# A graph layer on one core: six count banks of a chunk among the products in front, tables of 26 or 24 pairs, key words widened on ScalarE

### Which function is being tuned?

```python
msg = x[src] + edge_attr                       # (206250, 128)
agg = segment_sum(msg, dst, num_segments=6250)
h = relu(agg @ W1 + b1) @ W2 + b2
h = (h - mean(h)) * rsqrt(var(h) + EPS) * ln_w + ln_b     # over all of h
sub = h - gn_ms * mean(h, axis=0)
h = gelu(sub * rsqrt(mean(sub ** 2, axis=0) + EPS) * gn_w + gn_b) + x
out = layernorm(x + h)
```

### What does the change do?

- `AHEAD` goes from 4 to 6: banks 0 to 5 of the next chunk are counted among the products, so 19 are left in the stage between. The places move with it: the bursts stand behind banks 8, 12, 16, 20 and 24, the last of them behind the last bank.
- The batches have 26, 24, 26, 24 and 26 pairs (125 and one pad at the end) in place of 25 and a pad each; a bank may draw on two of them. The fourth batch of a chunk is made ahead of the addition of the chunk before.
- The keys: VectorE splits the words with three integer operations (`split_words`), ScalarE converts them (`widen_words`), VectorE joins them with one addition (`join_keys`). The check that counts covering edges moves from VectorE to two ScalarE operations (`count_cover`).
- ScalarE copies the turned keys behind bank 20 and not behind the last bank.
- `place` has one buffer in place of two; `iota_f` becomes a view of the bf16 `value_row`; some scratch tiles go.

```diff
-AHEAD = 4
-AHEAD_AT = (26, 31, 36, 41)
-HALVES_AT = (5, 9, 13, 17, 21)
-SUMS_AT = ({10: 0, 18: 1}, {6: 2, 14: 3})
-TURNS_AT = ({15: 0, 23: 1}, {11: 2, 19: 3})
+EDGES_OF = (0, 26, 50, 76, 100, 126)
+LAST_BANK = (6, 10, 16, 20, 25)
+AHEAD = 6
+AHEAD_AT = (22, 27, 32, 37, 42, 47)
+HALVES_AT = (8, 12, 16, 20, 24)
+SUMS_AT = ({13: 0, 21: 1}, {9: 2, 17: 3})
+TURNS_AT = ({16: 0, 24: 1}, {12: 2, 20: 3})
+KEYS_COPY_AT = 20
+COVER_AT = 4
...
+            def widen_words(c):
+
+                act.wait_ge(words_split, c * 3 + 3)
+                nc.scalar.copy(lo_f[0:PAIRS, :], lo_i[0:PAIRS, :]).then_inc(words_wide, 1)
+                nc.scalar.activation(node_f[0:PAIRS, :], node_i[0:PAIRS, :], ACT.Identity, scale=float(NT),
+                                     bias=pair_key[0:PAIRS, bass.ds(c, 1)]).then_inc(words_wide, 1)
+
+            def count_cover(c):
+
+                act.wait_ge(keys_made, c + 1)
+                nc.scalar.activation(off_middle[0:PAIRS, :], node_f[0:PAIRS, :], ACT.Abs, bias=middle[0:PAIRS, 0:1]
+                                     ).then_inc(keys_measured, 1)
+                act.wait_ge(keys_measured, c + 1)
+                nc.scalar.activation(off_middle[0:PAIRS, :], off_middle[0:PAIRS, :], ACT.Sign, scale=-1.0,
+                                     bias=middle[0:PAIRS, 1:2], accum_out=covered[0:PAIRS, bass.ds(c, 1)]
+                                     ).then_inc(cover_counted, 1)
...
                 act.wait_ge(chunk_summed, c + 1)
                 for k in range(AHEAD, BANKS):
                     copy_bank(c, k, odd)
                     if k in at:
                         copy_sums(first + at[k], at[k] % GPC)
+                    if k == KEYS_COPY_AT and more:
+                        copy_keys(c + 1)
...
                     copy_chunk(p * 2 + odd, odd, p * PER_PAIR + LEAD, SUMS_AT[odd])
-                    copy_keys(p * 2 + (odd + 1))
                     if odd:
                         copy_sums(p * PER_PAIR + (LEAD + PER_PAIR - 1), 0)
+                    widen_words(p * 2 + (odd + 2))
                     for k in range(AHEAD):
+                        if k == COVER_AT:
+                            count_cover(p * 2 + (odd + 2))
                         copy_bank(p * 2 + (odd + 1), k, 1 - odd)
...
                 for i in range(BANK):
-                    n = (k % BPB) * BANK + i
+                    n = k * BANK + i
+                    b = max(j for j in range(BATCHES) if EDGES_OF[j] <= n)
+                    n -= EDGES_OF[b]
...
                 if b < BATCHES - MARKED:
-                    dve.wait_ge(banks_done, c * BANKS + ((b + MARKED + 1) * BPB - BANKS + CREDIT))
+                    dve.wait_ge(banks_done, c * BANKS + (LAST_BANK[b + MARKED] - BANKS + CREDIT))
                 elif b >= MARKED:
-                    dve.wait_ge(banks_done, c * BANKS + ((b - MARKED + 1) * BPB + CREDIT))
+                    dve.wait_ge(banks_done, c * BANKS + (LAST_BANK[b - MARKED] + CREDIT))
...
             def even(c, p, last=False):
-                put(first, 0, after=True)
-                put(first + 1, 1)
+                put(first)
                 mark_pair(p, 3)
-                mark_batch(c, 3)
+                mark_batch(c, 4)
                 if not last:
                     mark_pair(p, 4)
-                mark_batch(c, 4)
+                    split_words(c + 2)
                 add(first, 0, base_of(first), c + 1)
+                put(first + 1)
                 if not last:
-                    make_keys(c + 2)
                     mark_pair(p, 5)
                     mark_pair(p, 6)
-                    put(first + 2, 0)
                     mark_batch(c + 1, 0)
+                    join_keys(c + 2)
                     stage_row(c + 3)
                     stage_tile(c + 4)
                     mark_batch(c + 1, 1)
                     add(first + 1, 1, base_of(first + 1), c + 1)
+                    put(first + 2)
                     mark_pair(p, 7)
                     mark_batch(c + 1, 2)
+                    mark_batch(c + 1, 3)
                     add_chunk(c, first + 2, 0)
```

More of the change, by code:

```diff
@@ L96, in gnn_kernel @@
     assert G_REST_E > G_HALF and EVEN < FULL
-    assert CHUNKS * CHUNK == N and CHUNKS % 2 == 1 and LEAD == HPC and PIECES[-1][1] == CHUNKS
+    assert CHUNKS * CHUNK == N and len(EDGES_OF) == BATCHES + 1 and CHUNKS % 2 == 1 and LEAD == HPC and PIECES[-1][1] == CHUNKS
     PASSES = -(-N // G_WINDOW)
@@ L106, in gnn_kernel @@
     AHEAD_N = AHEAD * NODES
-    assert AHEAD <= RING
+    assert AHEAD * BANK <= EDGES_OF[2] and EDGES_OF[-1] == PAIRS + 1
     SPAN = 2 * P
@@ L167, in gnn_kernel @@
         place_row = sb("place_row", [P, GROUPS])
-        place = sb("place", [P, 2, SPREAD])
+        place = sb("place", [P, SPREAD])
         slot_i = sb("slot_i", [P, 1], I32)
@@ L185, in gnn_kernel @@
         COVER = 14
-        iota_f = sb("iota_f", [P, P])
+        iota_f = value_row[:, :].rearrange("p (v r) -> p v r", r=INTER)[:, :, 0]
         prow_i = sb("prow_i", [P, 1], I32)
         prow_f = sb("prow_f", [P, 1])
-        pair_i = sb("pair_i", [P, CHUNKS + 3], I32)
-        pair_f = sb("pair_f", [P, CHUNKS + 3])
+        pair_key = sb("pair_key", [P, CHUNKS + 3])
         pair_w = sb("pair_w", [P, CHUNKS + 3])
@@ L196, in gnn_kernel @@
         tile_rows = sb("tile_rows", [P, CHUNKS + 3], I32)
+        pair_i = tile_rows[:, :]
         tile_slot = sb("tile_slot", [P, 1], I32)
@@ L202, in gnn_kernel @@
         near = sb("near", [P, P], I32)
-        iota_i = begins[:, 0:P]
         ones = begins[:, P:2 * P].bitcast(F32)
-        junk = sb("junk", [P, SPAN])
         lo_i = sb("lo_i", [P, P], I32)
-        hi_i = sb("hi_i", [P, P], I32)
-        node_i = junk[:, P:2 * P].bitcast(I32)
-        first_wide = junk[:, P:2 * P].rearrange("p (s w) -> p s w", s=SUBS)
+        node_i = sb("node_i", [P, P], I32)
+        lo_f = lo_i[:, :].bitcast(F32)
+        node_f = node_i[:, :].bitcast(F32)
+        first_wide = place[:, :].rearrange("p (s w) -> p s w", s=SUBS)
+        gap_flags = sb("gap_flags", [P, SUBS, 2])
         no_edges = lo_i[0:1, :]
-        lo_f = sb("lo_f", [P, P])
-        node_f = sb("node_f", [P, P])
         covered = sb("covered", [P, CHUNKS + 1])
-        turned_lo = sb("turned_lo", [P, BATCHES, BP], BF16)
-        turned_key = sb("turned_key", [P, BATCHES, BP], BF16)
+        turned_lo = sb("turned_lo", [P, PAIRS + 1], BF16)
+        turned_key = sb("turned_key", [P, PAIRS + 1], BF16)
         ident = sb("ident", [P, P])
         ones_b = sb("ones_b", [P, 1], BF16)
-        base_i = sb("base_i", [1, P], I32)
+        base_i = sb("base_i", [1, GROUPS], I32)
         wide = sb("wide", [P, 2])
@@ L221, in gnn_kernel @@
         sums = sb("sums", [P, D])
-        edge_dst, edge_src = lo_i[:, 0:G_TILES], hi_i[:, 0:G_TILES]
-        edge_dst_f = junk[:, 0:G_TILES]
+        edge_dst, edge_src = lo_i[:, 0:G_TILES], near[:, 0:G_TILES]
+        edge_dst_f = place[:, 0:G_TILES]
         pass_base = sb("pass_base", [P, 1])
@@ L226, in gnn_kernel @@
         st = sb("st", [P, 24])
+        middle = st[:, 22:24]
         banks = [psum(f"bank{i}", [P, 512]) for i in range(8)]
@@ L234, in gnn_kernel @@
         KEY0, LO0 = 0, P
+        off_middle = turn_ps[:, 2 * P:3 * P]
         zps = [banks[u][:, :].rearrange("p (k n) -> p k n", k=HC) for u in range(2)]
@@ L276, in gnn_kernel @@
         prep = sem("prep")
+        words_split = sem("words_split")
+        words_wide = sem("words_wide")
+        middle_ready = sem("middle_ready")
+        keys_measured = sem("keys_measured")
+        cover_counted = sem("cover_counted")
         keys_made = sem("keys_made")
@@ L441, in _ @@
         def _(pool):
-            pool.iota(iota_i[:, :], [[1, P]], base=0, channel_multiplier=0)
+            pool.iota(value_row[:, :], [[1, P], [0, INTER]], base=0, channel_multiplier=0,
+                      allow_small_or_imprecise_dtypes=True)
             pool.iota(prow_i[:, :], [[0, 1]], base=0, channel_multiplier=1)
@@ L541, in copy_keys @@
                 for at, to in ((LO0, turned_lo), (KEY0, turned_key)):
-                    nc.scalar.copy(to[:, :, 0:BATCH], turn_ps[:, at:at + PAIRS].rearrange("p (b n) -> p b n", n=BATCH)
-                                   ).then_inc(keys_ready, 1)
+                    nc.scalar.copy(to[:, 0:PAIRS], turn_ps[:, at:at + PAIRS]).then_inc(keys_ready, 1)
+            def widen_words(c):
[11 more added lines that the diff above has]
+                                     ).then_inc(cover_counted, 1)
             for g in range(LEAD):
                 if g == GPC:
[L547 to L551, removed]
+                    act.wait_ge(pads_ready, 1)
+                    copy_keys(0)
+                    count_cover(0)
                 copy_sums(g, g % GPC)
@@ L560, in copy_bank, with copy_chunk @@
                                ).then_inc(banks_free, 1)
-            def copy_chunk(c, odd, first, at):
+            def copy_chunk(c, odd, first, at, more=True):
```

(98 more changed lines are left out.)

15 lines of the change are left out of this document (7 added, 8 removed).

### What did one profiled run look like?

The page is one execution under the profiler, slowest core; times in us unless marked ns, Lnnn a source line. Parts: engine busy times, 40 slices in busy tenths (PEclk is TensorE's granted clock), DMA queues, the critical chain, the costliest instruction groups (busy, mean ns, idle before and its releaser), DMA issues.

```text
span 790.4 us, 25602 instructions
## 1 busy us (share of the span) xinstructions
PE 683.4 (86%) x9447; PEld 622.5 (79%) x9447; DVE 662.3 (84%) x1173; ACT 407.5 (52%) x858; POOL 101.7 (13%) x69
## 2 busy tenths in 40 slices
PE   1974998999999999999999999999999999999650
PEld 1953887988889888888888988888888888888530
DVE  5877988989899898998989889898998989735584
ACT  1923356445564456644565445654456545525464
POOL 2142101111011110111101110011100111000000
PEclk9976899999999999999999999999999999999865
DMA  7868365256552565535655356453564536341005
GB/s 174 281 211 252 97 201 177 84 171 202 187 180 95 169 202 171 181 113 169 200 159 182 120 174 199 145 186 115 190 199 128 192 113 204 107 131 33 0 0 162
DMA packets 88985, 123.61 MB, mean 156 GB/s; under 512 B 8572, under 2 KB 84446, under 8 KB 88763
## 3 DMA queue, kind: packets, MB, share of 16 engines
q1 hardware_dynamic: 82220, 116.30, 45.8%
q0 software_dynamic: 5744, 5.38, 2.5%
q10 hardware_dynamic: 1000, 1.65, 0.8%
HBM read 119.23 MB, written 4.03 MB: 156 GB/s over the span
## 4 chain that ended last, share of the span: by engine, by line
PE 79%; ACT 6%; DVE 4%; issue 4%; DMA 3%; ACTq 1%; DVEq 1%; SPq 0%; POOLq 0%
PE bank L760 38%; PE bank L726 18%; PE bank L679 12%; ACT counts L558 5%; PE bank L820 3%; PE bank L810 3%; PE bank L651 2%; PE bank L693 2%; DMA edges<-in_edge_attr_dram 1%; DVE pool_m L1044 1%; DMA begins<-listed,tile_slot 1%; DMA agg<-in_dst_dram 1%; PE bank L708 1%; DVE pool_m L1286 1%; ACT pool_m L635 1%
## 5 line engine op out<-in xcount | busy, mean ns | idle before, releaser
L558 ACT CAST counts<-bank 128x490 fp32r<-128x490 f32 x625 | 324.1, 611 | 289.8 <-PE bank L726 288.0
L760 PE MATMUL bank<-counts,x_hi 128*128 128x250 f32 x1225 | 303.0, 288 | 25.6 <-ACT counts L558 25.6
L760 PE MATMUL bank<-counts,x_lo 128*128 128x250 f32 x1225 | 291.4, 279 | 0.0
L760 PEld LDWEIGHTS bank<-counts,x_hi 128*128 128x128 f32 x1225 | 231.7, 189 | 29.5 <-ACT counts L558 29.5
L1044 DVE TENSOR_TENSOR pool_m<-value_row,turned_lo 128x3328 bf16<-128x3328 bf16 x125 | 236.1, 1889 | 7.4 <-ACT turned_key L542 7.3
L760 PEld LDWEIGHTS bank<-counts,x_lo 128*128 128x128 f32 x1225 | 231.5, 189 | 0.0
L726 PE MATMUL bank<-pool_m 128*128 128x98 bf16 x3125 | 206.2, 211 | 23.3 <-DVE pool_m L1044 12.5
L726 PEld LDWEIGHTS bank<-pool_m 128*128 128x128 bf16 x3125 | 161.8, 99 | 56.2 <-ACT counts L558 25.0
L1044 DVE TENSOR_TENSOR pool_m<-value_row,turned_key 128x2548 bf16<-128x2548 bf16 x125 | 185.0, 1480 | 0.0
L679 PE MATMUL bank<-edges,onehot 128*32 128x128 f32 x3228 | 122.3, 286 | 3.9 <-DMA edges<-in_edge_attr_dram 3.0
L463 POOL DMA_INDIRECT near<-listed,row_slot x27 | 54.8, 2030 | 528.6 <-DVE row_slot L1008 485.2
(11 more groups left out here) (154 smaller groups left out, 395.4 us busy)
## 6 DMA issues: line engine op xcount, KB each, us to landing
edges<-in_edge_attr_dram SPq DMA_DIRECT2D x134, 768.0 KB, 5.8
out_dram<-pool_m SPq DMA_DIRECT2D x6, 512.0 KB
agg<-in_dst_dram SPq DMA_DIRECT2D x1, 768.0 KB
agg<-in_src_dram ACTq DMA_DIRECT2D x1, 768.0 KB
listed<-agg ACTq DMA_DIRECT2D x1, 768.0 KB
begins<-listed,tile_slot POOLq DMA_INDIRECT x28, 4.0
near<-listed,row_slot POOLq DMA_INDIRECT x27
pool_m<-in_L_gnn_W_dram SPq DMA_DIRECT2D x2, 128.0 KB, 2.7
```

The lines of the kernel that those rows point to most:

```text
L558: nc.scalar.copy(counts[:, :, at:at + NODES], cps[k % RING][:, 0:NODES * NT].rearrange("p (n q) -> p q n", q=NT)).then_inc(banks_free, 1)
L760: last = nc.tensor.matmul(sps[:, 0:CHUNK], part[:, q, :], counts[:, q, at:at + CHUNK], start=(q == 0 and part is x_hi), stop=(q == NT - 1 ...
```

### How fast was the old version?

| what | before |
|---|---|
| median of 3 runs | 792.62 us |
| the profiled execution's own time / its span | 792.24 / 790.4 us |
| TensorE matmul busy | 683.4 us (86%) |
| VectorE busy | 662.3 us (84%) |
| ScalarE busy | 407.5 us (52%) |
| GpSimd busy | 101.7 us (13%) |
| mean granted TensorE clock | 0.959 |
| products (L760) on the chain that ended last | 38% |
| count matmuls (L726) on it | 18% |
| edge bursts (L679) on it | 12% |
| ScalarE's evictions (L558) on it | 5% |

### What was predicted before the run?

The prediction took ScalarE's evictions to bound the counting stage; -1.0 - 0.3 + 0.35 + 0.5 + 0.3 was put at about -0.2 us a chunk, 0.3 taken over 24 chunks: -7 us, so 785.5 us, range 777 to 795.

### Faster or slower?

The kernel now needs 1.5% less time.

The kernel takes 780.51 us (median) where it took 792.12 us: a ratio of 0.9847, 95% interval 0.9826 to 0.9869, 11.6 us or 1.5% faster. The range of 777 to 795 us holds it; the forecast of 785.5 us was 5 us too slow. One execution of four took 3544.15 us; the ratio is taken without it, and what it did stays open.

A forecast was written before the change was run, and what follows sets the result against it.

The forecast's parts named there:

- ScalarE's evictions set the counting stage, in every chunk: Counting stage, read from 399.59 to 410.98: ScalarE sets its length, evicting 21 banks at about 0.50 us each.
- The fifth table lands near 7.1 us, wanted near 6.5; charge 0.3 us: Counting stage: VectorE's fifth table decides bank 20, landing after TensorE asks for it; +0.3 us a chunk.
- Two evictions off ScalarE, the gap gone, the key copies in: about -0.95 us: Counting stage, ScalarE: two banks fewer -1.0 us, its 0.32 us gap gone -0.3, two key copies behind bank 20 +0.35.
- Two banks among the products cost 0.5 us: Product stage: the two moved banks cost TensorE 0.25 us each, +0.5 us a chunk on the path.
- VectorE's 1.8 us fewer operations a chunk: VectorE, each chunk: four narrow operations and 4 of 130 table columns fewer, near 1.8 us.
- 24 x -0.3 = -7 us: Whole loop: about -0.2 us a chunk, to -0.5 with the table hidden; 0.3 taken over 24 chunks gives -7 us.
- The way to the other side: the table late by its full 0.65 us, near 804 us: Every chunk: fifth table late, gap stays, +0.5 us a chunk, some 12 us; slower by over 0.3% given 0.16.

### Why the prediction held, and where its steps were off

The main cause of the 11.6 us is a table that came too late. TensorE counts bank 20 of a chunk from the last of five 0/1 tables that VectorE makes. Before the change that table landed 9.1 us into every second counting stage, TensorE stood 1.08 us for it, and the stage took 12.60 us where the other kind took 11.67. With nothing changed in the kernel before but this table 1.24 us shorter, the time went from 792.97 to 780.05 us, 12.9 us, and the long stage to 11.57. The trace puts 11.3 us of this into the counting stages. With the same shortening the kernel after gained only about 3 us (780.51 to 777.32, two runs taken at different times; 2.8 us in the stages of the traces). So the late table cost some 11 to 13 us before and costs about 3 now. With it out of the way in both, the rest of the change brings 780.05 - 777.32 = 2.7 us, which is near the spread of these runs (778.58 to 781.76 and 776.90 to 779.74).

The table is early for three reasons, and the first two need each other. The fourth table is made ahead of the addition of the chunk before, and its buffer is free by then because six banks of the next chunk are counted among the products. With the old order and six banks the kernel took 802.57 us; with the new order and four banks 791.01; with the new order alone in the kernel before 789.08. Only both together give 780.51. The third is that less stands in front of it: from the start of the fourth table to the landing of the fifth VectorE takes 7.3 us in the long stage, where the new order alone in the kernel before left 8.2, as one `place` and one `onehot` operation went behind the fifth table and the fourth has 24 pairs. The fifth table of the long stage landed at 9.1 us before, at 8.8 with the new order alone, at 8.1 with the whole change but four banks, and at 7.1 with the whole change. The third step is read from these traces; no run has it alone.

Point by point:

- *ScalarE's evictions set the counting stage, in every chunk.* This was read from one stage, 399.59 to 410.98, and it is where the argument failed. That stage was of the short kind, in which the evictions and the table happen to end together. In the long kind, 1 us longer, it was the table. The reading was half of the loop, and the stages shortened by 1.15 us in the mean (24 stages, 27.5 us in all) where the sum had 0.65.
- *The fifth table lands near 7.1 us, wanted near 6.5; charge 0.3 us.* The landing was right: 7.1 and 6.8 us. TensorE is ready for it near 6.8 and stands 6.1 us for it in the 20 chunks of the steady part, 0.3 a chunk. But most of that is hidden by the evictions: with the table shortened the stages lose 2.8 us in all, 0.1 each. And the charge was set against a stage that was taken to have no such wait before, where the late table cost 11.3 / 24 = 0.5 us a stage. So the term is 0.1 - 0.5 = -0.4 us, a saving, where the sum had +0.3.
- *Two evictions off ScalarE, the gap gone, the key copies in: about -0.95 us.* With the table short in both kernels the stages fell from 11.6 to 10.85 us, and by 0.79 in the mean of all 24. The direction held, the term was nearly 0.2 too large.
- *Two banks among the products cost 0.5 us.* They cost 0.6: the product stages went from 12.66 and 12.87 to 13.28 and 13.47 us. A bank and the ten product matmuls after it take 1.48 us, ten without a bank 1.17: that is 0.31 a bank, not 0.25.
- *VectorE's 1.8 us fewer operations a chunk.* The saving is real, 41 us in all, and 11 of them were worth nothing where they were made: with the widening back on VectorE the kernel took 780.19 us, as without, since VectorE still stood idle 1.9 to 2.4 us ahead of the fourth table. The whole change with four banks ahead has all of the saving (621.7 us busy) and took 791.01 us. What the traces tie the time to is what stands in front of the fifth table, and not VectorE's load.
- *24 x -0.3 = -7 us.* The terms as they stand (-1.0 - 0.3 + 0.35 + 0.5 + 0.3) add up to -0.15 us, or -3.6 us in all; 0.3 was taken as a value between that and the one with the table hidden. By the traces the three parts were -0.8 + 0.6 - 0.4, near -0.5 us a chunk, and the loop gave -12.7 us. The 3.6 us won ahead of the first product and the 4.9 us lost behind the last were not in the sum; they nearly cancel. What won the 3.6 us stays open: the first product starts between 84.0 and 87.6 us in all these kernels, and no run has this part alone. That the range held the result is in part luck: the largest effect was not in the sum, and the range was wide enough to take it.
- *The way to the other side: the table late by its full 0.65 us, near 804 us.* It did not happen, but the kernel with the fourth table put back behind the addition came out at 802.57 us by this mechanism.

The 4.9 us behind the last product are read from the traces; no run undid this part of the change alone. The stretch is 94.6 to 94.8 us in the three kernels that keep the old code there, and 99.1 to 100.2 in the five that have the new. Before the change two `place` buffers let VectorE write the last group's one early, and then begin the flag's operations at 696.06, 0.44 us behind the start of the last product. With one buffer it waits for the turn of the group before. The chain of waits of the kernel after (start us, us, what):

```profile
681.91 0.43 PE bank L719 x2
682.34 0.02 issue
682.37 0.29 DVE place L998
682.65 0.08 DVE wide L1220
...
683.59 0.15 DVE flag_i L1227
...
684.50 0.43 DVE agg L1089
...
686.58 0.30 DVE agg L1010
...
687.20 3.70 PE bank L838 x8
```

The same of the kernel before:

```profile
699.65 0.50 PE bank L693 x2
...
700.28 0.30 DVE agg L981
...
700.90 1.12 PE bank L810 x4
```

The flag's operations now start 3.15 us behind the last product's start, the two last additions come behind them, and the dense layers start at 7.8 us and not at 5.3. That is 2.5 of the 4.9 us.

### What carries over to other kernels?

Where a loop body has variants, read one stage of each before writing a sum: the wait that matters may stand in only one of them, and the wait's named releaser may be an engine that had long been done. A producer that is late because its buffer is freed late is helped little by a new order alone (3 us here) or by earlier freeing alone (10 us lost here); look for the pair, and for work in front of it that can go behind. To price such a wait, shorten the suspected operation and leave everything in its place; moving it changes what it waits for.

### What did the runs show of the hardware?

TensorE's clock fell for the dense layers' start, and this is most of the other half of the 4.9 us lost behind the last product. Windows of the kernel after (busy us of each engine (instructions), PEclk, DMA share, GB/s):

```profile
679.40:684.00 4.60, 4.19 (x69) 3.39 (x67) 1.19 (x8) 0.53 (x2) 0.00 (x0) 1.00 0.00 0
684.00:687.20 3.20, 0.00 (x0) 0.00 (x1) 0.99 (x3) 0.00 (x0) 0.00 (x0) 0.66 0.02 5
687.20:691.00 3.80, 3.80 (x9) 3.15 (x10) 0.00 (x0) 0.89 (x3) 0.00 (x0) 0.50 0.53 156
691.00:694.00 3.00, 3.00 (x13) 2.60 (x13) 0.90 (x2) 1.60 (x4) 0.00 (x0) 0.86 1.05 290
```

The same place of the kernel before:

```profile
695.60:700.90 5.30, 4.18 (x69) 3.38 (x68) 2.00 (x10) 0.53 (x2) 0.00 (x0) 1.00 0.01 2
700.90:702.90 2.00, 1.95 (x8) 1.43 (x8) 0.00 (x0) 0.84 (x3) 0.00 (x0) 1.00 0.30 39
```

Before, TensorE stood idle for 0.77 us and the granted clock stayed at 1.00 (2.4 GHz). After, it stood idle for 3.26 us, and the clock was 0.50 (1.2 GHz) for the next eight matmuls, which took 3.70 us where eight took 1.95, and back at 1.00 from 692 us on. The Trainium skill, "TensorE: Matmul & The Clock Gate", Part 1: The HAM clock gate, says that the throttled state is the default and that activity releases it; the two windows agree.
